# Graph attention's projections merged with its first maxima, chunk 0's masks made in the stage before, and a filled row in self attention replaced by transfers

## The chip, the cores and the metric

The kernel runs on all 8 cores of one Trainium2 chip. Each core has five engines with queues of their own: TensorE (PE in the profile, PEld its weight loads), VectorE (DVE), ScalarE (ACT), GpSimd (POOL) and SyncE (SP, which issues transfers here). A queue runs strictly in its written order, and engines wait for one another on semaphores. The metric is the device time of one execution in microseconds (us) on the slowest core, as a median over runs.

## The reference

The input is x, 4096 tokens of 128 features, and a 4096 x 4096 adjacency matrix of integers. Four blocks follow, each added to x after a layer norm:

```python
x = x + gnn0(layernorm(x), inlayer2, adj, ...)   # graph attention with additive logits
x = x + ffn0(layernorm(x), ...)                  # shared MLP + top 2 of 4 experts
x = x + gnn1(layernorm(x), adj, ...)             # 2-head dot-product graph attention
x = x + ffn1(layernorm(x), ...)                  # causal self attention, 4 heads x 4 experts, small MLP
```

The third block is the one that most of the change is in:

```python
q, k, v = (x @ Wq), (x @ Wk), (x @ Wv)           # each split in 2 heads of 64
scores = einsum('nhd,mhd->hnm', q * 64**-0.5, k)
scores = where(adj > 0, scores, -9e15)
attn = softmax(scores)                            # over the 4096 keys
sat = einsum('hnm,mhd->nhd', attn, v).reshape(4096, 128)
out = concat([sat[:2048] @ weightr, sat[2048:] @ weightd]) + bias
return leaky_relu(out, 0.01)
```

## The kernel before

Every core computes the first three blocks for all tokens and the last for its own 512. A stage is a program of its own: one list of instructions for each engine, with a meeting of all engines at its end. A chunk is 512 tokens (CW), so there are 8 (NC); a tile is 128 tokens, 32 in all.

**The experts' stage** (`stage_moe`, lines 611 to 875) runs over the 8 chunks. TensorE multiplies, ScalarE applies the activations and scales a bias share, VectorE adds the results to X from TensorE's banks (`add`), GpSimd adds the bias shares. At a chunk's end VectorE takes the layer norm's statistics of its tiles (`tile_stats`). SP loads weights ahead of the stage and has nothing to do inside it.

**Graph attention** (`stage_graph_attention`, from line 878) has, after its layer norm, two programs.

The first makes the projections. Its 32 units are (head, q or k, chunk), in that order. TensorE multiplies a unit into one of four banks (`pp`, line 988). ScalarE copies the result to 16 bits: one copy for a q unit (line 1009), two copies of half the partitions for a k unit (lines 1011 and 1012). VectorE then stores the rest, the float32 result less its 16-bit part (lines 1023 and 1026), which frees the bank. Eight value items go the same way through two banks of their own (lines 994, 1015 and 1033). At the end 32 matmuls sum V over the tokens into one row (line 1000), and VectorE copies that (lines 1035 to 1039). After every second unit VectorE also turns one adjacency tile of 128 x 1024 integers into an additive mask, 0 or -2^60 (`to_mask`, line 927): these are chunk 0's 16 masks. SP reads the tiles into four buffers (`read_adj`, line 919).

The second program attends. For each chunk of queries it first needs a maximum over all keys for each query and head. For one tile of queries and 1024 keys, TensorE computes a block of scores with two half-array matmuls (lines 1263 and 1264) into one of two slots (`pm`), and VectorE adds the mask and takes the maximum in one instruction (line 1152, with a short read of its accumulator). That is 16 blocks for a head and a chunk; line 1152 waits for the maximum before it. Four small instructions then make the row of maxima, which TensorE turns over (`row`, line 1273) and VectorE stores as two extra rows of q (line 1171).

Then come 64 units of a chunk, 32 key tiles for each head. For a unit TensorE multiplies scores with the keys as output partitions (lines 1304 and 1306) and adds the transposed mask with four matmuls (line 1309); ScalarE takes the exponential twice, in 32 bits (line 1242) and in 16 (line 1245); the difference, the low part, is taken by GpSimd (line 1133) for two units of three and by VectorE (line 1212) for the third; TensorE multiplies the values with the high part (line 1319) and later, for several units at once, with the low part (`tails`, lines 1332 to 1335).

The order of all this is written out by `schedule`: each step gets a place on a scale of units and the list is sorted by it. Every engine walks that one list and takes its own steps. While chunk c runs its units, VectorE makes chunk c+1's masks (`convert`, through one buffer, the tile `A`) and maxima, one block of both heads every 3.6 units. Chunk 0's masks are there already, but its 32 maxima stand ahead of the first unit and nothing beside them.

**Self attention** (`stage_self_attention`, from line 1359) projects first (`sa_sxT`), then VectorE copies the core's own columns out of it (`sa_sxo`, line 1538), which the q projections on TensorE (line 1496) need. GpSimd meanwhile fills constants (line 1470), among them one row of ones in the keys' buffer `KS` and the whole of `NP`; SP waits for all of these before it moves the first parts (lines 1455 and 1462). The V operand is split in three parts: ScalarE makes two, VectorE the remainders and the third part (line 1564).

Of the kernel before, what the change touches and what calls it, by code (L numbers as in the profile page):

```python
# [21 lines left out]
P = 128  # L22
N = 4096
# [96 lines left out]
def stage_layernorm(k, tag, Y, YT=None, load=None, known=0):  # L120
# [3 lines left out]
    with ExitStack() as ctx:  # L124
        st = k.sb(ctx, f"{tag}_st", [P, 5, NT], F32)
# [441 lines left out]

def build(nc, a, out):

    with ExitStack() as top:  # L570
# [7 lines left out]
        with ExitStack() as ctx:  # L578
            Y = k.sb(ctx, "moe_Y", [P, NT, D], F32)
            YT = k.sb(ctx, "moe_YT", [P, N], F32)  # L580
            stage_moe(k, a, Y, YT)
        stage_graph_attention(k, a)
# [28 lines left out]
def stage_moe(k, a, Y, YT):  # L611
# [8 lines left out]
    with ExitStack() as ctx:  # L620
# [52 lines left out]
        with nc.Block() as block:  # L673
            @block.gpsimd
# [142 lines left out]
            def _(dve):  # L817
# [44 lines left out]
                for c in range(NC):  # L862
# [15 lines left out]
def stage_graph_attention(k, a):  # L878
# [5 lines left out]
    QW = N // 4  # L884
    QN = 4 * CT
    AS = 4
# [9 lines left out]
    with ExitStack() as outer:  # L896
        qA = k.sb(outer, "ga_qA", [P, H, N], F16)
        kA = k.sb(outer, "ga_kA", [P, H, N], F16)
        qB = k.sb(outer, "ga_qB", [KB, H, N], F16)
        kB = k.sb(outer, "ga_kB", [KB, H, N], F16)  # L900
        V = k.sb(outer, "ga_V", [P, NT, H, 2 * DH + 1], F16)
        sumV = k.sb(outer, "ga_sumV", [1, H, DH + 1], F32)
        We = k.sb(outer, "ga_We", [BR, 2, H, D + 1], F32)
        We2 = k.sb(outer, "ga_We2", [P, 2, H, D + 1], F32)
        bias = k.sb(outer, "ga_bias", [P, D], F32)
        A = k.sb(outer, "ga_adj", [P, QW], I32)
        NM0 = k.sb(outer, "ga_nm0", [P, CT, N], BF16)
        adj_in = [k.sem(f"ga_adj_in{s}") for s in range(AS)]
        converted = k.sem("ga_converted")

        def read_adj(sp, n, slot, tile):

            c, q = divmod(n, QN)
            t, w = q // 4, q % 4
            if n >= QN:
                sp.wait_ge(converted, n)
            elif n >= AS:
                sp.wait_ge(converted, n + 1 - AS)
            sp.dma_start(tile, a["adj"][(c * CT + t) * P:(c * CT + t + 1) * P, w * QW:(w + 1) * QW]).then_inc(adj_in[slot], 16)

        def to_mask(dve, n, slot, tile, masks):

            q = n % QN
            t, w = q // 4, q % 4
            uses = n // AS + 1 if n < QN else QN // AS + n - QN + 1
            dve.wait_ge(adj_in[slot], 16 * uses)
            dve.tensor_scalar(masks[:, t, w * QW:(w + 1) * QW], tile, 0.0, -BIG, ALU.is_le, ALU.mult).then_inc(converted, 1)  # L927

        with ExitStack() as ctx:
            YT = k.sb(ctx, "ga_YT", [P, N], F32)  # L930
            Wq = k.sb(ctx, "ga_Wq", [P, H, P], F32)
            Wk = k.sb(ctx, "ga_Wk", [P, H, P], F32)
            Wv = k.sb(ctx, "ga_Wv", [P, D], F32)
            A2 = k.sb(ctx, "ga_adj2", [P, AS - 1, QW], I32)
            staged = [A[:]] + [A2[:, i] for i in range(AS - 1)]
            one16 = k.sb(ctx, "ga_one16", [P, 1], F16)
            ones_row = k.sb(ctx, "ga_ones_row", [2, CW], F16)
            sums = k.sb(ctx, "ga_sums", [1, H, 2 * DH + 1], F32)
            loaded, late, filled = k.sem("ga_loaded"), k.sem("ga_late"), k.sem("ga_filled")
            projected, his, los = k.sem("ga_projected"), k.sem("ga_hi"), k.sem("ga_lo")  # L940
            vals, vhigh, vmoved = k.sem("ga_values"), k.sem("ga_vhigh"), k.sem("ga_vmoved")
            vsum, vsum_ok = k.sem("ga_vsum"), k.sem("ga_vsum_ok")
            units = [(h, s, c) for h in range(H) for s in range(2) for c in range(NC)]
            def load(sp):
                for h in range(H):
                    for r in range(2):
                        for W, name in ((Wq, "Wq"), (Wk, "Wk")):
                            sp.dma_start(W[:, h, r * DH:(r + 1) * DH], a[name][:, h * DH:(h + 1) * DH]).then_inc(loaded, 16)
                sp.dma_start(Wv[:], a["Wv"]).then_inc(loaded, 16)
                for s, name in enumerate(("weightr", "weightd")):  # L950
                    w = a[name].rearrange("(h i) o -> i h o", h=H)
                    for dst in (We[0:DH], We2[0:DH], We2[DH:P]):
                        sp.dma_start(dst[:, s, :, 0:D], w).then_inc(late, 16)
                sp.dma_start(bias[:], a["bias"].rearrange("(o n) -> o n", o=1).broadcast_to([P, D])).then_inc(late, 16)
# [7 lines left out]
            with nc.Block() as block:  # L962
                @block.sync
                def _(sp):
# [4 lines left out]
                    for n in range(QN):  # L969
                        read_adj(sp, n, n % AS, staged[n % AS])  # L970
# [1125 lines left out]
```

## Time and profile before

| What | us |
|---|---|
| median of 3 runs | 1942.3 |
| lowest, highest run | 1940.58, 1971.77 |
| the profiled execution's own time | 1950.13 |
| its span, slowest core (core 2) | 1948.3 |
| the shortest span of its cores (core 3) | 1929.4 |
| TensorE busy over the span | 1660.6 |
| VectorE busy over the span | 1473.0 |
| ScalarE busy over the span | 1058.5 |
| GpSimd busy over the span | 1020.1 |

The profile is one execution, and what it shows in order of time is the slowest core. "Busy" adds up the durations of an engine's instructions; a high share over the whole span is a mean over stages with different limits, so the stages have to be read one by one. The span runs from the first to the last instruction; the execution's own time is 1.8 us more. The granted clock is TensorE's, as a share of its full speed.

### The profile page before, as it was taken

Reading aid. Unit: us, or ns where it says so; the run is one execution under the profiler, and the core shown is the slowest. Engines: PE = TensorE matmul, PEld = TensorE weight load, DVE = VectorE, ACT = ScalarE, POOL = GpSimd, SP = SyncE. Lnnn points to the kernel's source line nnn. Section 1 sums busy time; section 2 is a strip of 40 time slices with the busy share of each in tenths; the row PEclk is TensorE's granted clock in tenths of the full one; section 3 lists DMA queues with packets and bytes.
Section 4 is the critical chain, followed back from the end, with each engine's and each line's share of the span. In section 5 each row is a group of like instructions: output and inputs, shape, how many; then the busy total and the mean of one; then the engine's idle time right before and its main releaser. Section 6 shows DMA issues by size and latency. Waiting matters only on the chain. (4 is left out here: it accounts for less than half of the span.)

```text
span 1948.3 us, 36636 instructions; the slowest of 8 cores (1929.4 to 1948.3 us)
## 1 busy us (share of the span) xinstructions
PE 1660.6 (85%) x13628; PEld 1046.4 (54%) x13628; DVE 1473.0 (76%) x2807; ACT 1058.5 (54%) x1903; POOL 1020.1 (52%) x842
## 2 busy tenths in 40 slices
PE   3688888888997849999999999999997689999992
PEld 3587888878544414444444444444444346666661
DVE  4688888996556687787878787878624688888875
ACT  0244444445584607767676767676775535444551
POOL 0387777886342005545545555555553436666670
PEclk9888888998798859999999999999998879999995
DMA  6455555540002303232323232323100400000000
GB/s 201 160 163 165 165 163 160 171 129 22 1 1 69 127 7 109 77 99 77 104 75 105 77 99 74 101 77 98 44 2 26 104 4 1 1 1 1 2 1 10
DMA packets 49895, 149.63 MB, mean 77 GB/s; under 512 B 10165, under 2 KB 14293, under 8 KB 49590
## 3 DMA queue, kind: packets, MB, share of 16 engines
q1 hardware_dynamic: 49142, 145.72, 24.7%
q8 instruction: 109, 1.79, 0.4%
q0 software_dynamic: 576, 1.57, 0.3%
q14 instruction: 68, 0.56, 0.1%
HBM read 141.86 MB, written 0.26 MB: 73 GB/s over the span
## 5 line engine op out<-in xcount | busy, mean ns | idle before, releaser
L1133 POOL TENSOR_TENSOR ga_probs_lo<-ga_probs,ga_probs_hi 128x512 f16<-128x512 f32 x336 | 401.0, 1207 | 462.0 <-ACT ga_probs_hi L1245 462.0
L1242 ACT ACTIVATE ga_probs<-ga_pt 128x512 f32<-128x512 f32 x512 | 306.8, 599 | 248.2 <-PE ga_pt L1309 245.5
L369 POOL TENSOR_TENSOR gat_logits<-gat_logits,gat_nm 128x512 f32<-128x512 f32 x240 | 323.0, 1379 | 113.7 <-DVE gat_logits L407 113.7
L1152 DVE CUSTOM_DVE_ANT_0 ga_junk<-ga_pm,ga_nm 128x1024 bf16<-128x1024 f32 x256 | 311.6, 1217 | 48.8 <-PE ga_pm L1264 43.2
L1245 ACT ACTIVATE ga_probs_hi<-ga_pt 128x512 f16<-128x512 f32 x512 | 306.2, 598 | 0.9 <-PE ga_poB L1335 0.9
L1603 POOL TENSOR_TENSOR sa_probs_lo<-sa_probs 128x1024 f16<-128x1024 f32 (+2 forms) x192 | 216.7, 1142 | 140.4 <-ACT sa_probs L1729 139.9
L510 PE MATMUL gat_po<-gat_V,gat_probs 128*128 128x129 f32 x2048 | 277.9, 292 | 0.4 <-ACT gat_probs L467 0.4
L467 ACT ACTIVATE gat_probs<-gat_logits,gat_f2s 128x512 f32<-128x512 f32 x256 | 182.5, 721 | 157.9 <-PE gat_po L510 78.0
L510 PEld LDWEIGHTS gat_po<-gat_V,gat_probs 128*128 128x128 f32 x2048 | 256.6, 203 | 3.0 <-ACT gat_probs L467 2.2
L1729 ACT ACTIVATE sa_probs<-sa_pt 128x1024 f32<-128x1024 f32 (+15 forms) x256 | 159.6, 624 | 177.9 <-PE sa_pt L1674 176.4
L1309 PEld LDWEIGHTS ga_pt<-identb,ga_nm 128*128 128x128 bf16 x2048 | 158.8, 98 | 123.2 <-issue 1.7
L1304 PE MATMUL ga_pt<-ga_qA,ga_kA 128*128 128x512 f16 x512 | 195.2, 381 | 17.5 <-ACT ga_probs_hi L1245 16.5
L407 DVE SCALAR_TENSOR_TENSOR gat_logits<-gat_pr,gat_f2s,gat_rows 128x512 f32<-128x512 f32 x256 | 180.5, 737 | 25.4 <-ACT gat_rows L459 23.6
L1309 PE MATMUL ga_pt<-identb,ga_nm 128*128 128x128 bf16 x2048 | 198.6, 219 | 0.0
L1306 PE MATMUL ga_pt<-ga_qB,ga_kB 66*128 66x512 f16 x512 | 195.8, 382 | 0.0
L1319 PE MATMUL ga_poA<-ga_probs_hi,ga_V 128*128 128x512 f16 x512 | 194.8, 381 | 0.7 <-ACT ga_probs_hi L1245 0.5
L1212 DVE TENSOR_TENSOR ga_probs_lo<-ga_probs,ga_probs_hi 128x512 f16<-128x512 f32 x176 | 131.1, 745 | 70.3 <-ACT ga_probs_hi L1245 70.0
L927 DVE TENSOR_SCALAR ga_nm<-ga_adj 128x1024 bf16<-128x1024 int32 x128 | 105.9, 827 | 54.4 <-DMA ga_adj<-in_adj 41.6
L564 DVE TENSOR_SCALAR gat_nm<-gat_adj 128x1024 bf16<-128x1024 int32 x128 | 135.2, 1059 | 12.7 <-DMA gat_adj<-in_adjT 12.7
L1332 PE MATMUL ga_poB<-ga_probs_lo,ga_V 128*32 128x512 f16 x1024 | 138.2, 384 | 2.6 <-DVE ga_uB L1232 1.7
L1334 PE MATMUL ga_poB<-ga_probs_lo,ga_V 128*1 128x512 f16 x512 | 135.6, 380 | 0.0
L1335 PE MATMUL ga_poB<-ga_probs_hi,ga_V 128*1 128x512 f16 x512 | 135.6, 380 | 0.0
(314 smaller groups left out, 2976.7 us busy)
## 6 DMA issues: line engine op xcount, KB each, us to landing
gat_adj<-in_adjT SPq DMA_DIRECT2D x128, 512.0 KB, 5.0
ga_adj<-in_adj SPq DMA_DIRECT2D x128, 512.0 KB, 3.8
in2T<-in_inlayer2T SPq DMA_DIRECT2D x1, 2048.0 KB, 11.9
sa_KS<-sa_khi SPq DMA_DIRECT2D x16, 128.0 KB, 2.8
sa_QS<-sa_qhi POOLq DMA_DIRECT2D x8, 128.0 KB, 3.8
sa_KS<-sa_klo SPq DMA_DIRECT2D x8, 128.0 KB, 2.6
sa_causA<-in_causal_rows SPq DMA_DIRECT2D x1, 512.0 KB
sa_QS<-sa_qlo POOLq DMA_DIRECT2D x4, 128.0 KB, 4.1
```

What stands on the lines that cost most here:

```text
L369: pool.tensor_tensor(L[:, u % LS], L[:, u % LS], NM[:, c % 2, j], ALU.add).then_inc(masked_pool, 1)
L467: nc.scalar.activation(Pr[:, u % PSL], L[:, u % LS], ACT.Exp, bias=g.f2s[:, 0, j:j + 1]).then_inc(probs, 1)
L510: mm = nc.tensor.matmul(po[:, c % 2, t, 0:D + 1], Pr[:, u % PSL, t * P:(t + 1) * P], g.V[:, j, :], start=(j == 0 and t % 2 == 0), stop=Fal ...
L1133: pool.tensor_tensor(Pl[:, n % HSL], Pr[:, n % PSL], Ph[:, n % HSL], ALU.subtract).then_inc(lows_pool, 1)
L1152: dve.tensor_tensor_reduce(junk[:], pm[:, i % 2], NM[c % 2][:, q // 4, keys], 1.0, -2 * BIG, ALU.add, ALU.max, mx[:, h, q // 4, q % 4:q % ...
L1242: nc.scalar.activation(Pr[:, n % PSL], pt[:, n % 2], ACT.Exp).then_inc(probs, 1)
L1245: nc.scalar.activation(Ph[:, n % HSL], pt[:, n % 2], ACT.Exp).then_inc(highs, 1)
L1304: nc.tensor.matmul(pt[:, n % 2], kA[:, h, j * P:(j + 1) * P], qA[:, h, queries], start=True, stop=False, skip_group_check=True)
L1306: nc.tensor.matmul(pt[:, n % 2], kB[:, h, j * P:(j + 1) * P], qB[:, h, queries], start=False, stop=False, skip_group_check=True)
L1309: mm = nc.tensor.matmul(pt[:, n % 2, t * P:(t + 1) * P], NM[c % 2][:, t, j * P:(j + 1) * P], k.identb[:], start=False, stop=(t == CT - 1), ...
L1319: nc.tensor.matmul(poA[:], V[:, j, h, 0:2 * DH], Ph[:, n % HSL], start=(j == 0), stop=(j == NT - 1), skip_group_check=True)
L1603: eng.tensor_tensor(Pl[:, u % PSL, :, o:OWN], Pr[:, u % PSL, :, o:OWN], high(u, o), ALU.subtract).then_inc(done, 1)
```

## The change

- The 16 tile reads and 16 masks of graph attention's chunk 0 move into the experts' stage. A new class `Graph` holds the buffer, the masks and the semaphores. SP reads there through the same four buffers; VectorE makes two masks at the end of each of the 8 chunks, between the additions and the statistics.
- Graph attention's two programs become one. The projections, now "items", take the four banks that the units and sums use later. The items and head 0's 16 maxima get places ahead of the first unit, one maximum every two items; a pair of heads no longer goes together for chunk 0. The order of the units is changed so that head 0's k units come right after its first q unit. Head 1's 16 maxima get places 1.0 to 28.0 and 0.8 more, among chunk 0's units of head 0, and its row follows at 29.6.
- In chunk 0 all 64 low parts go to GpSimd. From chunk 1 on it is two of three as before.
- Chunk 1's conversions and maxima change their places: four blocks 7.2 units apart, then twelve 2.55 units apart from 31.2.
- Work buffers are shared to make room: the layer norm's result and transpose lie in chunk 1's mask buffer, the weights in the output buffer. The maxima get two buffers, one for odd and one for even chunks.
- In self attention the row of ones in `KS` is moved by four transfers from a filled row of 512; of `NP` one row is filled instead of all; the third part of V goes from VectorE to GpSimd, behind GpSimd's transfers.

```diff
+class Graph:
+    def read_adj(self, sp, adj, n):
...
+        slot = n % self.AS if n < self.QN else 0
+        if n >= self.QN:
+            sp.wait_ge(self.converted, n)
+        elif n >= self.AS:
+            sp.wait_ge(self.converted, n + 1 - self.AS)
...
 # stage_moe
+            @block.sync
+            def _(sp):
+                for n in range(gm.QN):
+                    gm.read_adj(sp, a["adj"], n)
...
                     dve.wait_ge(added, CT * U * (c + 1))
+                    for n in range(c * gm.QN // NC, (c + 1) * gm.QN // NC):
+                        gm.to_mask(dve, n, gm.NM0)
                     if c == NC - 1:
                         dve.wait_ge(summed, N_EXP * NC)
...
 # stage_graph_attention
+        first = [(0, 0, 0)] + [(0, 1, c) for c in range(NC)]
+        units = first + [(0, 0, c) for c in range(1, NC)] + [(1, s, c) for s in range(2) for c in range(NC)]
+        ITEMS = len(units) + NC
...
+            banks = (pt[:, 0], pt[:, 1], poA[:], poB[:])
             def schedule():
-                at = []
+                at = [(-100 + n, "item", 0, n) for n in range(ITEMS + 1)] + [(-98.8 + n, "low_item", 0, n) for n in range(ITEMS + 1)]
+                for m in range(QN):
+                    q = m % CT * 4 + m // CT
+                    for h, start in ((0, -96.5 + 2.0 * m), (1, 1.0 + 1.8 * m)):
+                        at += [(start, "score_max", 0, ((h,), q)), (start + 0.8, "max", 0, (h, q))]
+                at += [(-64.0, "row", 0, 0), (29.6, "row", 0, 1)]
...
-                    for q in range(QN):
+                    for q in range(QN if c >= 1 else 0):
                         start = t0 - U + 0.5 + H * q * step
-                        at += [(start - 2.5, "convert", c, q)]
-                        if c == 0:
-                            at += [(start + h * step, "score_max", c, ((h,), q)) for h in range(H)]
-                            at += [(start + h * step + 0.01, "max", c, (h, q)) for h in range(H)]
...
+                        if c == 1:
+                            start = 4.2 + 7.2 * q if q < 4 else 31.2 + 2.55 * (q - 4)
+                        at += [(start - 2.5, "convert", c, q), (start, "score_max", c, (range(H), q))]
+                        at += [(start + 0.05 + h * APART, "max", c, (h, q)) for h in range(H)]
...
-            on_pool = [u for u in range(U) if u % POOL_EVERY]
+            on_pool = [n for n in range(NC * U) if n < U or n % POOL_EVERY]
...
+                    def item(n):                                    # TensorE
+                        if n >= PP:
+                            pe.wait_ge(los, min(n - PP + 1, len(units)))
+                            if n - PP >= len(units):
+                                pe.wait_ge(vmoved, n - PP + 1 - len(units))
...
+                        else:
+                            pe.wait_ge(vmoved, NC)
...
                     def scores(c, u):
+                        if n == 0:
+                            pe.wait_ge(vsum_ok, 1)
+                            pe.wait_ge(late, LATE)
...
 # stage_self_attention
+                    sp.wait_ge(filled, 6)
+                    for h in range(H):
+                        sp.dma_start(KS[MR:KR, h].rearrange("p (c n) -> p c n", n=CW),
+                                     ones_row[:].unsqueeze(1).broadcast_to([1, NC, CW])).then_inc(moved_in, 16)
                     sp.wait_ge(late, 16 * 5)
-                    sp.wait_ge(filled, 6)
                     sp.wait_ge(seen_at, 1)
...
-                                                    (KS[MR:KR], 1.0), (NP[:], 1.0))):
+                                                    (ones_row[:], 1.0), (NP[ONE:ONE + 1], 1.0))):
...
+                    for c in range(NC):                             # GpSimd, behind its transfers
+                        tiles = slice(c * CT, (c + 1) * CT)
+                        pool.wait_ge(vmids, c + 1)
+                        pool.tensor_tensor(Vb[:, tiles, :, ONE + 1:KR], rest[:, c % 2], Vb[:, tiles, :, DH:ONE],
+                                           ALU.subtract).then_inc(vmoved, 1)
```

## Rows read from the trace of the kernel before

**Rows 1.** spans and clock of all cores; core 2 is traced.

```profile
core 2: 1948.3 us, clock 0.931
```

**Rows 2.** busy us by stretch: TensorE, weight loads, VectorE, ScalarE, GpSimd, clock, DMA.

```profile
580.00:590.00 10.00, 10.00 (x59) 5.09 (x58) 5.36 (x21) 8.73 (x22) 4.57 (x4) 1.00 0.01 2
...
621.00:680.00 59.00, 48.12 (x160) 25.00 (x160) 36.34 (x59) 32.76 (x56) 1.93 (x8) 0.88 0.45 143
...
680.00:728.00 48.00, 19.66 (x75) 4.29 (x76) 41.83 (x74) 1.28 (x1) 0.00 (x0) 0.54 0.04 11
...
728.00:819.00 91.00, 87.19 (x749) 40.30 (x747) 70.77 (x116) 64.33 (x124) 47.84 (x40) 0.98 0.32 94
```

**Rows 3.** order of time, projections: start, us, engine, line, out<-in, count, idle before.

```profile
629.00 0.69 DVE L927 TENSOR_SCALAR ga_nm<-ga_adj 128x1024 bf16<-128x1024 int32 x1 [4.32 <-DMA ga_adj<-in_adj]
...
639.56 0.59 ACT L1011 ACTIVATE ga_kA<-ga_pp 64x512 f16<-64x512 f32 x1
...
640.79 0.59 ACT L1011 ACTIVATE ga_kA<-ga_pp 64x512 f16<-64x512 f32 x1
...
648.13 0.67 DVE L927 TENSOR_SCALAR ga_nm<-ga_adj 128x1024 bf16<-128x1024 int32 x1
...
649.93 0.67 DVE L927 TENSOR_SCALAR ga_nm<-ga_adj 128x1024 bf16<-128x1024 int32 x1
...
671.23 2.34 PE L994 MATMUL ga_pv<-ga_Wv,ga_YT 128*128 128x128 f32 x16 [0.24 <-DVE ga_V L1033]
...
674.99 3.73 PE L1000 MATMUL ga_ps<-ga_V,ga_one 128*1 128x258 f16 x32 [1.42 <-DVE ga_V L1033]
...
678.76 0.41 DVE L1035 COPY ga_sums<-ga_ps 1x258 f32<-1x258 f32 x1 [3.83 <-PE ga_ps L1000]
```

**Rows 4.** order of time, first maxima and chunk 0's start.

```profile
680.06 0.37 PE L1263 MATMUL ga_pm<-ga_kB,ga_qA 64*128 64x512 f16 x1 [1.34 <-PEq L962]
...
680.28 0.37 PE L1263 MATMUL ga_pm<-ga_kB,ga_qA 64*128 64x512 f16 x1
...
721.70 1.22 DVE L1152 CUSTOM_DVE_ANT_0 ga_junk<-ga_pm,ga_nm 128x1024 bf16<-128x1024 f32 x1 [0.17 <-DVE ga_mx L1152]
...
723.11 1.22 DVE L1152 CUSTOM_DVE_ANT_0 ga_junk<-ga_pm,ga_nm 128x1024 bf16<-128x1024 f32 x1 [0.17 <-DVE ga_mx L1152]
...
736.29 1.23 DVE L1152 CUSTOM_DVE_ANT_0 ga_junk<-ga_pm,ga_nm 128x1024 bf16<-128x1024 f32 x1 [0.17 <-DVE ga_mx L1152]
...
737.44 0.69 DVE L1212 TENSOR_TENSOR ga_probs_lo<-ga_probs,ga_probs_hi 128x512 f16<-128x512 f32 x1
```

**Rows 5.** order of time, VectorE in chunk 0; then the adjacency reads' landing.

```profile
734.28 0.69 DVE L927 TENSOR_SCALAR ga_nm<-ga_adj 128x1024 bf16<-128x1024 int32 x1 [1.83 <-DMA ga_adj<-in_adj]
...
738.75 0.69 DVE L927 TENSOR_SCALAR ga_nm<-ga_adj 128x1024 bf16<-128x1024 int32 x1 [0.63 <-DMA ga_adj<-in_adj]
...
DMA to landing us min/median/max: 3.5/3.8/8.1
```

**Rows 6.** lines 927 and 1133: duration ns least/median/most, first and last start.

```profile
L927 DVE TENSOR_SCALAR ga_nm<-ga_adj x128: 668/693/1587, 629.0 to 1385.2; 128x1024 bf16<-128x1024 int32 x128
...
L1133 POOL TENSOR_TENSOR ga_probs_lo<-ga_probs,ga_probs_hi x336: 1150/1159/1702, 733.2 to 1485.5; 128x512 f16<-128x512 f32 x168
```

**Rows 7.** order of time, the end of the experts' stage.

```profile
603.75 1.64 DVE L96 BATCH_NORM_STATS2 ln_bn<-X 128x6 f32<-128x128 f32 x8
```

**Rows 8.** order of time, self attention's projections and its first maximum.

```profile
1514.06 13.75 POOL L1470 MEMSET sa_KS<- 1x16384 f16 x1
...
1520.17 7.92 DVE L1538 COPY sa_sxo<-sa_sxT 128x512 f32<-128x512 f32 x1 [11.88 <-ACT sa_sxT L1515]
...
1528.19 6.48 PE L1496 MATMUL sa_pp<-sa_sxo,sa_W 128*128 128x512 f32 x8 [8.78 <-DVE sa_sxo L1538]
...
1534.51 7.03 PE L1496 MATMUL sa_pp<-sa_sxT,sa_W 128*128 128x512 f32 x16
...
1560.46 1.01 PE L1657 MATMUL sa_pm<-sa_KS,sa_QS 96*128 96x512 f16 x2 [6.28 <-PEq L1445]
```

More of the change, by code:

```diff
@@ L577, in build @@
             stage_gat(k, g, a["adjT"])
[L578 to L582, printed above, removed]
+        with ExitStack() as mid:
+            gm = Graph(k, mid)
+            with ExitStack() as ctx:
+                gm.stage_first(k, ctx)
+                Y = k.sb(ctx, "moe_Y", [P, NT, D], F32)
+                YT = k.sb(ctx, "moe_YT", [P, N], F32)
+                stage_moe(k, gm, a, Y, YT)
+            stage_graph_attention(k, gm, a)
         with ExitStack() as ctx:
@@ L1114, in low_done @@
             def low_done(c, u):
-                before = sum(1 for x in on_pool if x <= u)
-                return (lows_pool, c * len(on_pool) + before) if u in on_pool else (lows_dve, c * (U - len(on_pool)) + u + 1 - before)
+                n = c * U + u
+                before = sum(1 for x in on_pool if x <= n)
+                return (lows_pool, before) if n in on_pool else (lows_dve, n + 1 - before)
             with nc.Block() as block:
@@ L1152, in maximum @@
                         dve.tensor_tensor_reduce(junk[:], pm[:, i % 2], NM[c % 2][:, q // 4, keys], 1.0, -2 * BIG,
-                                                 ALU.add, ALU.max, mx[:, h, q // 4, q % 4:q % 4 + 1]).then_inc(reduced, 1)
+                                                 ALU.add, ALU.max, mx[:, c % 2, h, q // 4, q % 4:q % 4 + 1]).then_inc(reduced, 1)
                         if q == QN - 1:
@@ L1231, in _ @@
                             dve.wait_ge(out_done, c * H + i + 1)
-                            dve.tensor_copy(uB[:], poB[:]).then_inc(moved_b, 1)
+                            dve.tensor_copy(uB[:], poB[0:BR]).then_inc(moved_b, 1)
                 @block.scalar
                 def _(act):
+                    def item(n):
+                        bank = banks[n % PP]
+                        if n < len(units):
+                            h, s, c = units[n]
+                            cols = slice(c * CW, (c + 1) * CW)
+                            act.wait_ge(projected, n + 1)
+                            if s == 0:
+                                nc.scalar.activation(qA[:, h, cols], bank, ACT.Copy, scale=DH ** -0.5).then_inc(his, 2)
+                            else:
+                                nc.scalar.activation(kA[DH:P, h, cols], bank[DH:P], ACT.Copy).then_inc(his, 1)
+                                nc.scalar.activation(kB[0:DH, h, cols], bank[0:DH], ACT.Copy).then_inc(his, 1)
+                        elif n < ITEMS:
+                            c = n - len(units)
+                            act.wait_ge(vals, c + 1)
+                            nc.scalar.activation(V[:, c * CT:(c + 1) * CT, :, DH:2 * DH], bank.rearrange("p (t h d) -> p t h d", t=CT, h=H),
+                                                 ACT.Copy).then_inc(vhigh, 1)
                     for what, c, i in plan:
-                        if what == "scores":
+                        if what == "item":
+                            item(i)
+                        elif what == "scores":
                             n = c * U + i
@@ L1261, in maximum @@
                         t, w = q // 4, q % 4
+                        if c == 0 and h == 0 and t == 0:
+                            pe.wait_ge(his, 2 * (1 + 2 * (w + 1)))
                         queries = slice(c * CW + t * P, c * CW + (t + 1) * P)
@@ L1336, in tails @@
                                              skip_group_check=True).then_inc(used, 1)
+                    pe.wait_ge(loaded, 16 * 9)
                     for what, c, i in plan:
-                        if what == "scores":
+                        if what == "item":
+                            item(i)
+                        elif what == "scores":
                             scores(c, i)
```

352 lines of the change are left out of this document (162 added, 190 removed).

## The prediction, as it was put on record

> **What bounds the kernel now.** I read the cores' spans, then busy time by stretch, then the order of time inside the stretches that the edits touch. The profiled execution took 1950.1 us with a span of 1948.3 us on its slowest core, which is core 2, the one traced [rows 1]. It lies 0.4% above the median of the runs, 1942.3 us. All sums below are differences; I take them from the profiled time and carry them to the median.
>
> No one engine bounds the span. Graph attention has three parts [rows 2]. From 621 to 680 us are the projections, TensorE 48 of 59 us busy. From 680 to 728 us are chunk 0's first maxima: VectorE is 42 of 48 us busy, TensorE 20, ScalarE and GpSimd nearly idle, and the granted clock is 0.54. From 728 us run the eight chunks, with TensorE 87 of 91 us busy at 0.98. The first two parts take 107 us in a row and each leaves idle what the other uses. The change overlays them.
>
> **The first two parts.** Before, an item's k half is paced by ScalarE: 1.23 us for two copies. A pair of q items with a mask takes VectorE 1.80 us, three operations of 0.60. The stage also stands still 4.3 us for the first adjacency tile. Two value items take 2.34 us on TensorE, the sums over V 3.7 us, the copy 0.4 us [rows 3]. One maximum costs VectorE 1.41 us when the next is a maximum, which waits for it, and 1.15 us when something else follows [rows 4]. So in the new order a q pair plus one maximum costs 2 x 0.60 + 1.15 = 2.35 us, and a k pair on VectorE the same, below ScalarE's 2.46.
>
> Stepping along the new order, where TensorE may be four items ahead: start and first copy 2.5 us; eight k items of head 0, 8 x 1.23 = 9.8; fifteen q items, 7.5 x 2.35 = 17.6; eight k items of head 1, 9.8; eight value items, 8 x 1.17 = 9.4 (the last two maxima and head 0's row lie beside them); the last value item through ScalarE and VectorE 1.5; sums, copy and hops 4.4. That is 55.0. I add 1 us for the row, where TensorE and VectorE wait for each other: 56. The program boundary at 680 us is gone inside that. 107 - 56 = **-51 us**. The ends: if the 16 maxima are not covered, the old 59 us plus 16 x 1.15 less 16 masks of 0.60 gives 68 less a stall of 4.3, about 65, so -42. If TensorE alone bounds, 32 items of two passes, 0.88 each [rows 8], with values, sums and maxima, are about 49, so -58. Clearing the bank costs nothing, under the sums on TensorE; uncovered it is one VectorE operation of 0.6 to 0.7.
>
> **Chunk 0.** Head 1's 16 maxima now lie in its first half. On TensorE each is a pair that follows the last at 0.22 us [rows 4]: 3.5 us. GpSimd takes all 64 lows at 1.16 us median [rows 6], 74 us in a chunk of some 95, so it covers them, and VectorE loses its 22. The reads of chunk 1's adjacency are what I expect to bite. The order puts conversions 4 to 15 only 2.55 units apart, and there is one buffer: a conversion frees it, the transfer is issued, the next conversion waits. That loop was measured at 734.28 to 738.75, 4.47 us [rows 5]. The window of 91 us ends about plan place 61.8 [rows 2]; without its 32 pairs (7 us) a unit costs 1.36 us, so 2.55 units with two pairs are 3.9 us, less than the loop. Queued behind a waiting conversion on VectorE are two maxima, and TensorE, in order, stops at the score pair that needs their slots; scores and values wait behind it. So: to conversion 4 at place 27.3, 27.3 x 1.36 + 24 x 0.22 = 42.4; eleven loops, 49.2; after conversion 15, itself and three maxima with a hop, 3.7; to place 61.8, 3.5. Sum 98.8 against 91.0, +7.8. The five-maxima clusters in the first half fill the two slots: about 0.7 us each, four times, +2.8. Chunk 0's first units no longer run at the low clock, -1.5. I take **+9 us**. Ends: +2 (only the pairs, less the clock) and +20 (every loop a GpSimd low longer).
>
> A port could make it the higher end. The trace: a conversion takes 693 ns in the median and up to 1587; a low on GpSimd 1159 and up to 1702 [rows 6]. The Trainium skill, SBUF — State Buffer, Who interferes with whom, has VectorE and GpSimd take one shared pair exclusively, whoever starts first, which speaks against giving GpSimd every low; by that rule at its worst each of chunk 0's 12 close conversions would wait a whole low, the rival of that name and 1906 us. By the median rows the sum stays at 1892.
>
> **The experts' stage.** Two conversions per chunk go to VectorE, which is 5.4 of 10 us busy there while TensorE is 10 of 10 [rows 2]. Sixteen of 0.69 are 11 us, 1.4 per chunk, in some 4.6 us of idle per 10 us, about a chunk; TensorE covers them, and with that cover gone they would cost 10 us. Their reads run four ahead on SP, which has no other work then. The last pair has no cover: it stands between the last additions and the last statistics, at 603.75 us [rows 7]. **+1.4 us**, ends 0 and +4.
>
> **Self attention.** GpSimd's fill of one row, 16384 elements, ran 13.75 us from 1514.06. VectorE's copy of the own columns began at 1520.17 and took 7.92 us: it ended 0.28 us after the fill. TensorE waited 8.78 us for it and then ran its first eight passes in 6.48 us where sixteen later took 7.03, the low clock [rows 8]. The fill becomes 512 elements and four short transfers, which SP issues ahead of its wait for the own columns, when it has nothing else to move. The next fill shrinks to one row of 2048 elements, an eighth of the 13.75 us, and now ends before the copy starts. Copy done at 1520.9: -7.2. With a gap of only 1.7 us the clock should hold: 8 x (0.81 - 0.44) = -3. GpSimd gets eight subtractions behind its queue of 12 transfers, about 1.2 us each by its lows [rows 6], beside ScalarE's three copies of 0.6 [rows 3] per chunk, which then set the pace at 1.8. SP's 24 key transfers follow the projections and move with them. So the next program starts at 1550 instead of 1560.4: **-10 us**, ends -7 and -11.
>
> **Sum.** -51 + 9 + 1.4 - 10 = -50.6 us: 1899.5 for an execution like the profiled one, and 1942.3 - 50.6, about **1892 us**, for the median. Chunks 1 to 7 and the last stage keep their order.
>
> **Rivals.**
> Port lock in chunk 0: each of 12 close conversions waits a low of 1.16 us. +14: 1906. For it: conversions up to 1587 ns; against: a median of 693 while GpSimd was 53% busy. 0.12.
> The loop does not bind: TensorE lags or the landing (3.5 at best [rows 5]) is quicker. Chunk 0 +2: 1885. Against: the measured cadence. 0.10.
> The maxima are not covered, VectorE and ScalarE taking turns: -42 instead of -51: 1901. 0.08.
> The masks do not hide: 14 conversions at the worst 1.59 on TensorE's path, +22: 1914. For: GpSimd adds in this stage; against: the idle. 0.03. That would be the change not doing what it says.
> Slower: the three engines go in lock step through the banks, item by item. k items 0.88 + 1.23 + 0.60, q items 0.88 + 0.60 + 0.60, sixteen of each; values 2.47; maxima 16 x 1.41; the end 4.4: 124 us instead of 107. +17 + 9 + 1.4 - 10 = +17: 1959; with TensorE's passes at the low clock as in [rows 8], another 24: 1983. It decides when an item costs 1.27 us more than I say. Against: with four banks before, k items came at ScalarE's own 1.23 [rows 3], so there was no lock step. 0.02.
>
> **How the numbers follow.** My forecast has 0.65. From the ends, the sum could reach 1875 and 1917; with the rivals, 1876 to 1911 leaves about 2 in 10 out. The 2% bound, about what a measurement of this kernel tells from no change, is 1903.4 us. Most of the forecast, all of the second rival and half of the third are below it: faster by over 2% 0.78, within 2% 0.20, slower 0.02.
>
> **What would show it.** Right: scores of chunk 0 start about 56 us after the first projection; the granted clock there near 1; in chunk 0's second half conversions 4.5 us apart with VectorE waiting for the adjacency's transfer; the copy of the own columns under 1 us and the first self-attention maximum some 30 us after that copy begins, not 40 [rows 8]. Wrong: gaps on TensorE at each maximum among the projections, GpSimd late for the tails in chunk 0, or TensorE waiting for additions in the experts' stage.

## The result, and the profile after

The changed kernel ran in 1914.3, 1907.75 and 1912.67 us; two more, 1951.67 and 1970.52 us, in which one die had a lower granted clock, are left out, as such runs are everywhere below. The ratio to the kernel before on the same chip is 0.9846, with a 95% interval from 0.9803 to 0.9889: some 30 us faster, which is short of the 2% bound. The forecast was 50.6 us faster, 1892 us, with a range that ended at 1911.

The profiled execution took 1914.3 us. The cores again (span and granted clock of the traced, slowest core):

```profile
core 6: 1912.1 us, clock 0.943
```

Stage by stage the change can be read from marks that both kernels have: the first matmul of the experts' stage, the first projection, the first scores of a unit, VectorE's copy behind head 1's row of maxima (the tile `lone`; for chunk c+1 it stands near place 61.8 of chunk c), the last scores of a unit, the first block of self attention. The table gives the median over the eight cores of one profiled execution; "units" runs from the first to the last scores.

| us | before | after | difference | forecast |
|---|---|---|---|---|
| experts' stage to first projection | 127.3 | 130.4 | +3.1 | +1.4 |
| first projection to first scores | 103.8 | 53.2 | -50.6 | -51 |
| units | 754.1 | 778.0 | +23.9 | +9 |
| of these, chunk 0 | 91.1 | 108.6 | +17.5 | +9 |
| of these, chunks 1 to 6 together | 576.1 | 583.0 | +6.9 | 0 |
| last scores to first block of self attention | 76.1 | 66.4 | -9.7 | -10 |
| from there to the end | 389.5 | 389.0 | -0.6 | 0 |

Two terms stand where they were put. The loss is in one row, the units, and there in two places.

**The merged program.** Busy us by stretch (TensorE, weight loads, VectorE, ScalarE, GpSimd, granted clock, DMA) of the changed kernel, for the projections with head 0's maxima, and for chunk 0:

```profile
619.80:673.10 53.30, 48.30 (x197) 22.75 (x198) 45.27 (x80) 34.35 (x57) 1.94 (x8) 1.00 0.04 12
...
673.10:782.90 109.80, 95.77 (x790) 43.78 (x791) 82.48 (x134) 65.67 (x125) 73.12 (x62) 0.97 0.27 78
```

The first line holds the projections of the first stretch of [rows 2], without its masks, and half the maxima of the second. TensorE is busy for 48 us, as it was with the projections alone, and VectorE for 45 of 53 us, sixteen maxima among its stores, at a granted clock of 1.00. In order of time on TensorE (start, duration, line, what, idle before it):

```profile
633.28 0.39 PE L1299 MATMUL ga_pm<-ga_kB,ga_qA 64*128 64x512 f16 x1
633.28 0.39 PE L1300 MATMUL ga_pm<-ga_kA,ga_qA 64*128 64x512 f16 x1
633.60 1.98 PE L1277 MATMUL ga_pt<-ga_nm,ga_Z 128*128 128x512 f32 x4
...
663.95 0.38 PE L1309 MATMUL ga_pm<-identb,ga_ms 128*2 128x128 bf16 x4 [1.42 <-DVE ga_ms L1124]
...
668.84 3.74 PE L1288 MATMUL ga_pt<-ga_V 128*1 128x258 f16 x32 [1.62 <-DVE ga_V L1191]
```

A maximum's pair and two items alternate without a gap; the longest waits left are the row step (1.42) and the sums (1.62).

**The experts' stage.** VectorE at two chunk ends and at the last, then TensorE's one wait for an addition:

```profile
583.92 0.86 DVE L96 BATCH_NORM_STATS2 ln_bn<-X 128x6 f32<-128x128 f32 x4
...
592.60 2.40 DVE L607 TENSOR_SCALAR ga_nm<-ga_adj 128x1024 bf16<-128x1024 int32 x2
594.93 0.86 DVE L96 BATCH_NORM_STATS2 ln_bn<-X 128x6 f32<-128x128 f32 x4
...
601.52 1.29 DVE L607 TENSOR_SCALAR ga_nm<-ga_adj 128x1024 bf16<-128x1024 int32 x2
602.74 1.64 DVE L96 BATCH_NORM_STATS2 ln_bn<-X 128x6 f32<-128x128 f32 x8
...
596.96 1.16 PE L775 MATMUL moe_p<-moe_W,moe_H 64*128 64x128 f32 x16 [0.64 <-DVE X L909]
```

From one chunk's statistics to the next are 11.01 us, as in the kernel before, so the masks hide there, though a pair takes 2.40 us and not 1.39, two of 0.69. From the last chunk but one to the end it is 7.81 us, where the mask pair stands ahead of the statistics of [rows 7].

**Chunk 0.** Conversions on VectorE, from the first that stand 2.55 units apart to the last:

```profile
723.67 1.63 DVE L607 TENSOR_SCALAR ga_nm<-ga_adj 128x1024 bf16<-128x1024 int32 x1
...
729.36 1.20 DVE L607 TENSOR_SCALAR ga_nm<-ga_adj 128x1024 bf16<-128x1024 int32 x1 [1.52 <-DMA ga_adj<-in_adj]
...
754.75 0.81 DVE L607 TENSOR_SCALAR ga_nm<-ga_adj 128x1024 bf16<-128x1024 int32 x1 [1.90 <-DMA ga_adj<-in_adj]
...
759.40 1.64 DVE L607 TENSOR_SCALAR ga_nm<-ga_adj 128x1024 bf16<-128x1024 int32 x1 [1.29 <-DMA ga_adj<-in_adj]
...
775.17 1.50 DVE L607 TENSOR_SCALAR ga_nm<-ga_adj 128x1024 bf16<-128x1024 int32 x1 [1.11 <-DMA ga_adj<-in_adj]
```

Behind the first they are 5.15 us apart on this core (4.97 in the mean of all cores), not the 4.47 us of [rows 5], and VectorE waits for the transfer. The durations differ, 0.81, 1.20, 1.64, for one and the same operation. All sixteen of the chunk, as least/median/most in ns, and what VectorE waited for ahead of them:

```profile
L607 DVE TENSOR_SCALAR ga_nm<-ga_adj x16: 675/1096/1641, 673.5 to 775.2; 128x1024 bf16<-128x1024 int32 x16
...
  DMA ga_adj<-in_adj: 12.2, 9
```

The median was 693 ns over the kernel before [rows 6]. While the first of the five above ran, GpSimd was inside four low parts in a row:

```profile
722.48 4.95 POOL L1094 TENSOR_TENSOR ga_probs_lo<-ga_probs,ga_probs_hi 128x512 f16<-128x512 f32 x4 [2.95 <-ACT ga_probs_hi L1255]
```

**Chunks 1 and 2.** What TensorE waited for (us in total, times, longest), and VectorE's third of the low parts with their mean in ns:

```profile
PE ga_pm L1299 <- DVE ga_mx L1113: 3.6, 4, 1.5
PE ga_poB L1371 <- DVE ga_probs_lo L1173: 2.2, 2, 1.1
...
L1173 DVE TENSOR_TENSOR ga_probs_lo<-ga_probs,ga_probs_hi 128x512 f16<-128x512 f32 x41 | 34.1, 835 | 9.4 <-ACT ga_probs_hi L1255 9.0 <-DVE ga_Z L1143 0.4
```

On its traced core the kernel before had no wait of TensorE for a low part of VectorE in these two chunks.

**Self attention.** The copy of the own columns, the projections behind it, the first block:

```profile
1491.96 0.43 DVE L1591 COPY sa_sxo<-sa_sxT 128x512 f32<-128x512 f32 x1 [11.17 <-ACT sa_sxT L1568]
...
1492.49 3.67 PE L1549 MATMUL sa_pp<-sa_sxo,sa_W 128*128 128x512 f32 x8 [1.28 <-DVE sa_sxo L1591]
1496.00 7.03 PE L1549 MATMUL sa_pp<-sa_sxT,sa_W 128*128 128x512 f32 x16
...
1522.79 1.01 PE L1704 MATMUL sa_pm<-sa_KS,sa_QS 96*128 96x512 f16 x2 [7.72 <-PEq L1490]
```

The copy takes 0.43 us where it took 7.92, eight passes 3.67 at a granted clock of 1.00 where they took 6.48 at 0.51, and the first block comes 30.8 us after the copy's start, not 40.3 [rows 8].

### The profile page after: what moved, and what is told of

It reads as the page before. It is cut to its first block and busy times, and to the rows that moved or that the text cites. A ratio compares the mean times of both kernels' runs of the same rounds, so it can differ in the third digit from the quotient of the medians.

```text
span 1912.1 us, 36644 instructions; the slowest of 8 cores (1891.3 to 1912.1 us)
## 1 busy us (share of the span) xinstructions
PE 1648.3 (86%) x13628; PEld 1043.2 (55%) x13628; DVE 1462.5 (76%) x2772; ACT 1059.3 (55%) x1903; POOL 1054.1 (55%) x877
## 5 line engine op out<-in xcount | busy, mean ns | idle before, releaser
L1094 POOL TENSOR_TENSOR ga_probs_lo<-ga_probs,ga_probs_hi 128x512 f16<-128x512 f32 x363 | 439.1, 1224 | 398.4 <-ACT ga_probs_hi L1255 397.2
L1173 DVE TENSOR_TENSOR ga_probs_lo<-ga_probs,ga_probs_hi 128x512 f16<-128x512 f32 x149 | 117.3, 788 | 71.6 <-ACT ga_probs_hi L1255 70.5
L607 DVE TENSOR_SCALAR ga_nm<-ga_adj 128x1024 bf16<-128x1024 int32 x128 | 120.9, 950 | 55.4 <-DMA ga_adj<-in_adj 45.6
```

The source lines that it names most:

```text
L1094: pool.tensor_tensor(Pl[:, n % HSL], Pr[:, n % PSL], Ph[:, n % HSL], ALU.subtract).then_inc(lows_pool, 1)
```

## The experiments

All lengths are medians over the cores of one profiled execution, by the marks of the table above. Times of more than one run stand with their ratio to the kernel before on the same chip. The others ran once: e3 1910.81 us, e6 1910.26, e7 1914.68, e8 1935.91, e9 1900.78, e10 1907.11. e8's time holds more than its own stretch: on cores 6 and 7 the experts' stage, which its edit does not touch, took 141 us.

| kernel | projection to scores | chunk 0 | chunks 1 to 6 | units | last scores to self attention |
|---|---|---|---|---|---|
| before | 103.8 | 91.1 | 576.1 | 754.1 | 76.1 |
| after | 53.2 | 108.6 | 583.0 | 778.0 | 66.4 |
| e1, count restarted | 53.2 | 108.5 | 575.0 | 770.4 | 66.4 |
| e2, conversions spread | 53.2 | 102.9 | 581.4 | 770.4 | 66.3 |
| e3, e1 and lows shared | - | 113.7 | 576.8 | 776.5 | - |
| e4, e1 and e2 | 53.2 | 102.5 | 576.3 | 765.3 | 66.5 |
| e5, e4 and row gaps | 53.2 | 101.7 | 574.4 | 763.3 | 66.5 |
| e6, e4 and maxima ahead | 76.9 | 92.6 | 574.1 | 753.3 | 65.8 |
| e7, V's third part back | 53.2 | - | - | 776.1 | 66.4 |
| e8, fill back | 53.2 | - | - | 775.7 | 76.4 |
| e9, no reads in chunk 0 | 53.2 | 102.7 | 581.5 | 770.8 | 66.0 |
| e10, no lows in chunk 0 | 53.2 | 101.1 | 582.8 | 770.0 | 66.5 |
| e11, e5 and masks earlier | 53.2 | 101.7 | 575.0 | 763.7 | 67.0 |

**e1: the count of the shared low parts.** In the changed kernel the unit number n runs over all 512 units, and VectorE takes those with n divisible by 3. As 64 leaves 1 on division by 3, its share begins one unit earlier in each chunk, and is back at the old place in chunks 3 and 6 only.

```diff
-on_pool = [n for n in range(NC * U) if n < U or n % POOL_EVERY]
+on_pool = [n for n in range(NC * U) if n < U or n % U % POOL_EVERY]
```

> One edit to the changed kernel: VectorE's share of the low parts (every third unit) counts from the start of each chunk, as in the kernel before, and not over all 512 units; chunk 0's stay all on GpSimd. Theory 'phase': chunks 1 to 6 are 8 us longer in sum than before (+1.3, +2.4, -0.3, +1.6, +3.3, -0.3) because the third low part stands at another place between the maxima in chunks 1, 2, 4, 5, 7; with the count restarted their lengths go back to 95 to 97 each, the sum to within 2 us of before, the kernel about 8 us faster than the changed one. Rival 'something else in the chunks' (masks kept over two stages, clock): the same +6 to +8 stay. Chunk 0 stays at 108 to 110 by both.

Chunks 1 to 6 went from 98.0, 97.7, 94.9, 98.2, 98.6, 94.9 us to 96.7, 95.2, 94.9, 96.6, 95.9, 94.9: together 8.0 us less, and the units 7.6 us less. Chunk 0 stayed. The runs took 1901.96 and 1907.0 us, ratio 0.9778 (0.9754 to 0.9802). The waits of TensorE and VectorE's low parts in chunks 1 and 2 of this kernel:

```profile
PE ga_pm L1299 <- DVE ga_mx L1113: 1.5, 1, 1.5
...
PE ga_poB L1371 <- DVE ga_probs_lo L1173: 0.4, 1, 0.4
...
L1173 DVE TENSOR_TENSOR ga_probs_lo<-ga_probs,ga_probs_hi 128x512 f16<-128x512 f32 x45 | 33.8, 751 | 4.7 <-ACT ga_probs_hi L1255 4.6
```

Both waits and the mean of a low part (835 to 751 ns) went back. Over chunks 1 to 6 and all cores the two waits are 10.9 us in the changed kernel, 4.3 in e1 and 4.7 before; their fall of 6.6 us is most of the 8.0. The theory "phase" holds in its full size; which maximum a shifted low part holds up was not followed.

**e2: chunk 1's conversions spread over chunk 0.**

```diff
-at += [(start - 2.5, "convert", c, q), (start, "score_max", c, (range(H), q))]
+early = start - 2.5 if c > 1 else min(start - 2.5, 0.5 + 3.6 * q)
+at += [(early, "convert", c, q), (start, "score_max", c, (range(H), q))]
```

> One edit to the changed kernel: chunk 1's sixteen mask conversions stand 3.6 places apart over all of chunk 0 (as early as that is earlier than now); maxima, scores and everything else stay at their places. Theory 'loop': chunk 0 (108.5 us) ends when the last eleven conversions have gone through the one buffer, 5.15 us each (landing 4.1, conversion 1.1); with 3.6 places (5.2 us) for each there is no queue of them at the end, and chunk 0 falls to 94 to 99 us, the kernel by 10 to 14. Rival 'VectorE is full' (48 maxima, 16 conversions that wait for GpSimd): the same work is to be done, chunk 0 stays above 105.

Chunk 0 fell by 5.7 us to 102.9, between the two theories: the loop was there, but under it lies a floor that the first theory did not expect. The runs took 1900.96 to 1903.56 us, ratio 0.9772 (0.9751 to 0.9793). TensorE's waits in chunk 0:

```profile
PE ga_pm L1300 <- DVE ga_mx L1114: 5.0, 7, 1.3
PE ga_pm L1310 <- DVE ga_ms L1125: 3.6, 3, 1.8
```

So the floor has TensorE waiting for maxima (5.0 us) and in row steps (3.6).

**e3: chunk 0's low parts shared.**

```diff
-on_pool = [n for n in range(NC * U) if n < U or n % U % POOL_EVERY]
+on_pool = [n for n in range(NC * U) if n % U % POOL_EVERY]
```

> To e1 one edit more: chunk 0's low parts are shared as in all other chunks, every third on VectorE. It measures the lock between GpSimd and VectorE: conversions in chunk 0 took 0.69 to 1.64 us, mean 1.05, with all low parts on GpSimd. Theory 'loop': a conversion gets 0.1 to 0.2 us shorter, the eleven loops 1 to 2 us, against 21 low parts of 0.75 us = 16 us more on VectorE, which had some 25 us idle there: chunk 0 106 to 112. Rival 'GpSimd's lock holds VectorE up': conversions near 0.7 and chunk 0 below 104.

Conversions shortened from 1.04 to 0.90 us in the mean of chunk 0, inside the forecast of the first theory, but chunk 0 grew from 108.5 to 113.7 us, more than the 112 allowed: 22 low parts more on VectorE cost more than the shorter conversions gave back. Giving all low parts to GpSimd was worth 5 us, in spite of what follows in e10.

**e4: e1 and e2 together.**

> e1 and e2 together: the count of VectorE's low parts restarted in each chunk, and chunk 1's conversions spread over chunk 0. If both theories hold the gains add, 8 and 10 to 14 us below the changed kernel: 1888 to 1896 us, ratio to before 0.970 to 0.976. If only the phase holds 1905, if only the loop 1900, if neither 1913.

The runs took 1898.74 to 1900.5 us, ratio 0.9752 (0.9736 to 0.9767): the gains add for the most part. Each edit alone took 7.6 us off the units, both together 12.7, of which 6.1 in chunk 0 and 6.7 in chunks 1 to 6. The sum is under the forecast by what e2 fell short.

**e5: room around the row steps.**

```diff
-at += [(-64.0, "row", 0, 0), (29.6, "row", 0, 1)]
+at += [(-64.0, "row", 0, 0), (30.8, "row", 0, 1)]
...
-    start = 4.2 + 7.2 * q if q < 4 else 31.2 + 2.55 * (q - 4)
+    start = 4.2 + 7.2 * q if q < 4 else 31.2 + 2.3 * (q - 4)
```

> e4 with two more places moved: head 1's row step of chunk 0 from place 29.6 to 30.8, and chunk 1's maxima 5 to 16 at 2.3 places from each other instead of 2.55, so that both row steps stand farther behind the maximum that they need. In e2 chunk 0 took 102.9 us, 12 more than before, with PE waiting 3.6 us in three row steps and 5.0 us for maxima. Theory 'row steps': the waits of some 1.8 us in two of them go, chunk 0 99 to 100.5 us, kernel 2 to 3.5 us under e4. Rival 'the 16 maxima themselves': chunk 0 stays at 101.5 to 103.5, since the same work is only put closer together.

Chunk 0 went from 102.5 to 101.7 us; the runs took 1895.07 to 1898.18 us, ratio 0.9747 (0.972 to 0.9774), the same as e4. So the places of the row steps are not the floor.

**e6: head 1's maxima ahead of the first scores again.** From e4:

```diff
-    for h, start in ((0, -96.5 + 2.0 * m), (1, 1.0 + 1.8 * m)):
+    for h, start in ((0, -96.5 + 2.0 * m), (1, -63.5 + m)):
-at += [(-64.0, "row", 0, 0), (29.6, "row", 0, 1)]
+at += [(-64.0, "row", 0, 0), (-46.0, "row", 0, 1)]
```

> e4 with head 1's sixteen first maxima and its row step ahead of the first scores (behind head 0's row step), as the kernel before had them, instead of in chunk 0. Theory 'the floor of chunk 0 is head 1's maxima': without them chunk 0 falls from 102.5 to 91 to 94 us, though all its low parts stay on GpSimd; the first scores come 16 x 1.15 to 16 x 1.41 us and a row step later, 18 to 25 us, so units from the layer norm to the end gain nothing: 7 to 14 us above e4. Rival 'low parts on GpSimd alone are the floor' : chunk 0 stays above 97.

Chunk 0 fell to 92.6 us, within 1.5 us of before, with all its low parts still on GpSimd; TensorE now waits little for maxima there:

```profile
PE ga_pm L1300 <- DVE ga_mx L1114: 1.4, 3, 0.8
```

The first scores came 23.7 us later, and the one run took 1910.26 us. So head 1's sixteen maxima with their row are the floor: inside chunk 0 they cost 9.9 us, 0.62 us each; ahead of it 23.7 us, 1.5 us each.

**e7 and e8: the two parts of the self attention, each undone by itself.** In e7 VectorE takes V's third part again (the loop of the kernel before, and none on GpSimd). e8:

```diff
-    (ones_row[:], 1.0), (NP[ONE:ONE + 1], 1.0))):
+    (KS[MR:KR], 1.0), (NP[:], 1.0))):
...
-for h in range(H):
-    sp.dma_start(KS[MR:KR, h].rearrange("p (c n) -> p c n", n=CW),
-                 ones_row[:].unsqueeze(1).broadcast_to([1, NC, CW])).then_inc(moved_in, 16)
-    n += 1
```

> The changed kernel with one part of the self attention undone: V's third part back on VectorE. Theory 'copy behind the fill': the 9.8 us between the layer norm's output and the first masked scores came from GpSimd's fill of the ones (13.75 us) that VectorE's copy waited for, so they stay gone: 50 to 52 us from output to first scores, as in the changed kernel (50.8). Rival 'VectorE was too full there': 54 to 60.

> The changed kernel with the other part undone: GpSimd fills the ones rows of K and all of the scale tile, as before, and no transfers of ones; V's third part stays on GpSimd. Theory 'copy behind the fill': the stretch from the layer norm's output to the first masked scores goes back from 50.8 to 59 to 62 us. Rival 'the third part': it stays at 50 to 53.

e7 kept 66.4 us from the last scores to the first block of self attention, and 50.9 us from the layer norm's first output (the changed kernel 50.8). e8 went back to 76.4 us by the first measure and to 60.9 by the second (59.1 to 61.3 by core), as expected. The fill alone is the cause, and its rows in e8 show how:

```profile
1477.04 13.75 POOL L1514 MEMSET sa_KS<- 1x16384 f16 x1
...
1483.17 7.90 DVE L1587 COPY sa_sxo<-sa_sxT 128x512 f32<-128x512 f32 x1 [12.08 <-ACT sa_sxT L1564]
...
1491.17 6.59 PE L1545 MATMUL sa_pp<-sa_sxo,sa_W 128*128 128x512 f32 x8 [8.76 <-DVE sa_sxo L1587]
```

The fill ends at 1490.79, the copy 0.28 us later, as in [rows 8]. The two share no data and no semaphore. A copy that takes 0.43 us beside an idle GpSimd was held for the rest of the fill.

**e9: the changed kernel without chunk 1's reads.**

```diff
 def read_adj(self, sp, adj, n):
     c, q = divmod(n, self.QN)
+    if c == 1:
+        return
...
```

> The changed kernel with all its places, but chunk 1's sixteen adjacency reads are left out: its masks are made by the same sixteen conversions from a tile of ones that GpSimd fills once (so chunk 1 attends to all keys; same instructions, no transfers in chunk 0). Theory 'loop plus maxima': without any wait for a transfer chunk 0 falls from 108.5 us to the floor that e2 and e4 showed, 101.5 to 103.5, and no further. Rival 'the dense places': twelve conversions and 24 maxima 2.55 units apart are too much for VectorE by themselves, chunk 0 stays above 105. Rival 'the reads alone': chunk 0 falls below 100.

Chunk 0 took 102.7 us, at the floor of e2 and e4 and no lower. Two conversions in a row, in order of time:

```profile
725.66 1.39 DVE L609 TENSOR_SCALAR ga_nm<-ga_adj 128x1024 bf16<-128x1024 int32 x1
...
729.52 0.69 DVE L609 TENSOR_SCALAR ga_nm<-ga_adj 128x1024 bf16<-128x1024 int32 x1
```

They still last 0.69 to 1.63 us, but no transfer waits for their end: the distance of two is 4.27 us in the mean, taken here to be the pace of the maxima.

**e10: the changed kernel without GpSimd's low parts in chunk 0.**

```diff
 pool.wait_ge(probs, n + 1)
+if n < U:
+    pool.sem_inc(lows_pool, 1)
+    continue
...
```

> The changed kernel with all its places, but GpSimd's 64 low parts of chunk 0 are left out (it only passes the semaphore on; the buffers hold zeros at first), so GpSimd is idle in chunk 0. Theory 'lock': chunk 0's conversions stretched from 0.69 to 1.07 us in the mean because GpSimd's low part was under way; they now all take 0.67 to 0.72 us, the loop shortens from 5.15 to 4.5 to 4.8 us, and chunk 0 falls from 108.5 to 102 to 105. Rival 'transfers or VectorE's own order': conversions stay at 0.9 or more in the mean, chunk 0 at 107 or more.

The sixteen conversions of chunk 0, and two of them in order of time:

```profile
L607 DVE TENSOR_SCALAR ga_nm<-ga_adj x16: 674/693/695, 678.2 to 772.0; 128x1024 bf16<-128x1024 int32 x16
...
763.19 0.69 DVE L607 TENSOR_SCALAR ga_nm<-ga_adj 128x1024 bf16<-128x1024 int32 x1 [1.08 <-DMA ga_adj<-in_adj]
...
767.63 0.69 DVE L607 TENSOR_SCALAR ga_nm<-ga_adj 128x1024 bf16<-128x1024 int32 x1 [1.19 <-DMA ga_adj<-in_adj]
```

Not one is stretched; the loop is 4.52 us in the mean of all cores, and chunk 0 101.1 us, 7.5 less than in the changed kernel and a little below what the theory "lock" gave.

**e11: e5 with chunk 0's masks made in the first seven chunks of the experts' stage.**

```diff
-for n in range(c * gm.QN // NC, (c + 1) * gm.QN // NC):
+for n in range(c * gm.QN // (NC - 1), (c + 1) * gm.QN // (NC - 1) if c < NC - 1 else 0):
```

> e5 with one edit in the experts' stage: chunk 0's sixteen masks are made at the ends of the first seven of its chunks (two or three each) and none at the last. Theory 'the last pair has no cover': the experts' stage goes back from 130.1 to 128.4 to 128.9 us, 1.2 to 1.7 us less for the kernel. Rival 'the masks cost in every chunk': it stays at 129.6 to 130.5.

By the marks of the first table the stage went from 130.4 to 130.1 us, and to its last statistics from 114.9 to 114.35 (the 130.1 of the expectation was counted from a slightly different mark). By its size this is on the rival's side, but masks that cost in every chunk are not what the traces show (see the next section). VectorE at the last two chunk ends:

```profile
589.55 3.00 DVE L607 TENSOR_SCALAR ga_nm<-ga_adj 128x1024 bf16<-128x1024 int32 x3
...
592.47 0.86 DVE L96 BATCH_NORM_STATS2 ln_bn<-X 128x6 f32<-128x128 f32 x4
...
599.06 1.64 DVE L96 BATCH_NORM_STATS2 ln_bn<-X 128x6 f32<-128x128 f32 x8
```

The last gap shortened from 7.81 to 6.59 us. But three masks now stand at the end of the last chunk but one, and they push the last chunk's additions back: these end 112.7 us after the stage's first matmul, 0.6 later than in the changed kernel. The runs took 1894.18 to 1897.97 us, ratio 0.9721 (0.9687 to 0.9754). It is the fastest of all, and faster than the changed kernel by an interval that does not touch its own, though its interval overlaps those of e2, e4 and e5 and touches that of e1.

## Why the forecast was too low

**First two parts, -51.** Measured -50.6 over the cores, and -53.7 between the traced cores (107.0 to 53.3). The overlap is as the step has it: k items kept ScalarE's pace, and a pair of q items with its maximum took VectorE 2.34 us of the 2.35 said. That the number is met so closely is luck. The new stretch is 2.8 us shorter than the 56 said, and the old one was taken at 107 from the slowest core, where the median over the cores is 103.8; in the median the two errors cancel. The rivals "not covered" and "lock step" are out.

**Self attention, -10.** Measured -9.7. e7 and e8 show that the fill carries all of it, by the two terms of the step: the copy (7.9 to 0.43) and the eight passes (6.48 to 3.67).

**Experts' stage, +1.4.** Measured +3.1, inside its end of +4. The masks of the first six chunks are hidden, as said: on core 0 the additions of chunks 0 to 6 end at the same time after the stage's first matmul as before, to 0.1 us. The last pair, between the last additions and the statistics, costs 1.2 us, near the 1.4. What the step had at nothing is the pair at the end of the last chunk but one: on core 0 the last chunk's additions start 2.4 us later, and TensorE waits 0.64 us for one of them, a sign of being wrong that the forecast had named. They end 1.7 us later in the median of the cores.

**Chunk 0, +9: the step that failed first.** To conversion 4 the step gave 42.4 us; the trace shows 42.2 (673.09 to 715.33), so of the 2.8 us for the clusters and the 1.5 for the clock nothing is seen there. Then eleven loops of 4.47 us, 49.2. Measured over the cores were 8.33 us for the first and 4.97 for each of the other ten, 58.0: 8.8 us more, and the whole miss of the chunk is 8.5. Two terms were mis-sized:
- The loop's size: 4.47 stands for a conversion of 0.69 us and a landing. In chunk 0 the ten conversions last 1.05 us in the mean, and a landing with its hops 3.92 instead of 3.78. That the stretch is GpSimd's doing e10 shows: without its low parts the conversions are 0.69, the loop 4.52, and chunk 0 +10.0, a microsecond from the forecast. e9 shows that the loop carries most of it: the same stretch without transfers leaves chunk 0 at 102.7. The rival "port lock" had the mechanism and a chance of 0.12. Its price, a whole low part for each of twelve conversions, 14 us, was too high; taking the low parts away gave 7.5.
- The first loop also held head 1's row step at place 29.6, which the sum left out: 8.33 us, and 6.56 where there was no lock (e10). Small operations of the row were held too, on VectorE between the last maximum and TensorE's row matmuls, beside GpSimd's low parts:

```profile
717.67 0.78 DVE L1120 TENSOR_SCALAR ga_mc<-ga_mc 128x4 f32<-128x4 f32 x1
718.48 1.08 DVE L1122 CAST ga_ms<-ga_mc 128x4 f16<-128x4 f32 x1
...
714.58 4.95 POOL L1094 TENSOR_TENSOR ga_probs_lo<-ga_probs,ga_probs_hi 128x512 f16<-128x512 f32 x4 [1.48 <-ACT ga_probs_hi L1255]
```

Each of the two takes 0.17 us in e10, and the second ends here 0.03 us after the last of the four low parts. In the mean of the cores TensorE waits 3.5 us in chunk 0 for these steps, 3.6 in e2 and 3.8 in e9, but 1.4 in e10. So the lock costs outside the loop as well.

The forecast weighed the median conversion of [rows 6], which came from a GpSimd 53% busy, against a lock, and kept the median. By the Trainium skill (SBUF — State Buffer, Who interferes with whom) the port pair that VectorE and GpSimd share goes exclusively to whoever starts first. The runs agree with this rule: 0.69 us for all sixteen with GpSimd idle, up to 1.64 with it busy. The same section has a VectorE instruction with at most one operand from SBUF, outside the modes with two ports, keep clear of that pair. The traces agree: a maximum, with one operand from TensorE's bank and one from SBUF, took 1.22 us in the mean beside a GpSimd busy for 73 of 110 us and in e10 beside an idle one, as in [rows 4]. Apart from any rule, a loop adds durations up, so the mean was the number to take: on the traced core of the kernel before, the 112 conversions made beside low parts last 0.85 us in the mean.

The lower end, +2, was wrong as well. It priced a maximum in chunk 0 at TensorE's 0.22 us. Without a queue of loops (e2, e9) chunk 0 is still 11.6 to 11.8 us above before, and e6 puts 9.9 of that on head 1's maxima and row, 0.62 us each. So "the loop does not bind" could not have given 1885: the loop with a lock lies at 108.6, and under it, with a lock still, the floor of the maxima at 102 to 103. e10's 101.1 lies a little lower, and its row steps are shorter too. That is why taking away either the reads or the low parts gains 5.9 to 7.5 us, and no more. Both together were not taken away.

**"Chunks 1 to 7 and the last stage keep their order", 0: the step that failed second.** They keep the order of maxima and conversions, but not which unit's low part is VectorE's. The line stood in the diff: the number n in it counts over all chunks, where u before counted within one. It cost 6.9 us in chunks 1 to 6, and e1 took 7.6 to 8.0 back. No rival held it.

**Sum.** The terms now are -50.6, +3.1, +23.9, -9.7 and -0.6, -34 us; the cores' median span fell by 31.8 us (1934.2 to 1902.4), as medians of parts need not add up, and the runs by 30. The forecast was too low by the 8.5 us of chunk 0, the 7 of the chunks behind it and 1.7 of the experts' stage; the 3 or 4 us left lie between the cores' medians and the slowest core, which the runs time.

## What to carry to other kernels

Price an operation at the duration that it has beside the neighbours that it will have: a median over a stage where the other engine was half idle hides a lock, and the lock costs where others wait for the stretched operation, here a loop through one buffer and a row of small steps. When a number that selects an engine changes what it counts over, write out the first two periods: a remainder of 1 moves every following chunk by a unit. And before a bound is called removed, work out the next one; here it lay 6 us below.

## What was not expected of the hardware

- A copy on VectorE that shares no data and no semaphore with GpSimd's fill was held until the fill ended: 7.90 us instead of 0.43 (e8 against the changed kernel). The kernel before had this on all eight cores, and the forecast took it from [rows 8].
- An operation on 128 x 4 numbers, 0.17 us by itself, was held as long as a large one: up to 1.08 us on the traced core.
- A pair of conversions in the experts' stage lasts 2.40 us where GpSimd adds beside it, and 1.29 at the end of the stage; the steady pace of 11.01 us hides it.
- VectorE's own low parts, two operands from SBUF, lasted 835 ns in the mean with the shifted share and 751 with the restarted one, beside nearly the same number of GpSimd's (86 and 84 in chunks 1 and 2).
